# Layer 3 feed-forward: residual rows in sorted order, and routed tiles scattered straight to the output

### What does this kernel compute?

```python
logits = jnp.einsum('td,ed->te', x, router_w)
top_idx = jnp.argmax(logits, axis=-1)
score = jax.nn.sigmoid(jnp.max(logits, axis=-1))
onehot = jax.nn.one_hot(top_idx, n_experts, dtype=x.dtype)
xs = x * score[:, None]
g = jnp.einsum('td,edf->etf', xs, expert_gate)
u = jnp.einsum('td,edf->etf', xs, expert_up)
h = jax.nn.silu(g) * u
eo = jnp.einsum('etf,efd->etd', h, expert_down)
moe_out = jnp.einsum('te,etd->td', onehot, eo)
sh = jax.nn.silu(x @ shared_gate) * (x @ shared_up) @ shared_down
return (moe_out + sh).reshape(seq, bs, d)
...
x = x + jnp.tanh(g_ffn[3]) * _L3_ffn_ref(_layernorm(x, axis=-1), L3_ffn_router_w, ...)
```

### What was edited?

Residual rows of `x` (with the shared expert added) are scattered by the same slots to a new DRAM array `sorted_r`, which is zeroed beforehand, and fetched in one DMA as `rest`, 23 tiles in the sorted order. VectorE multiplies each routed tile by the gate and adds its `rest` tile. Tiles 0 to 7 (`EARLY3` = 8) are only multiplied as they come out of PSUM, and `rest` is added to tile j after tile j + 8 was done. GpSimd scatters the finished rows by token number straight to the output, whose array now has spare rows behind it that the host cuts off. The load back of `expert_y`, the final VectorE pass and the four stores are gone.

```diff
--- before.py
+++ after.py
@@ -57,6 +57,7 @@
 C3 = E3 * F3 // P
 CS3 = F3 // P
 R3 = NT + E3 - 1
+EARLY3 = 8
 NG = 4
 GROUPS = [(g * R3 // NG, (g + 1) * R3 // NG) for g in range(NG)]
 
@@ -122,7 +123,7 @@
     k.zero = sb("zero", [P, D + 1])
 
     k.sorted_x = nc.dram_tensor("sorted_x", (R3 * P, D + 1), f32).ap()
-    k.expert_y = nc.dram_tensor("expert_y", (NTOK + R3 * P, D), f32).ap()
+    k.sorted_r = nc.dram_tensor("sorted_r", (R3 * P, D), f32).ap()
     k.combine = nc.dram_tensor("combine", (E0, NTOK), f32).ap()
     k.negb = sb("negb", [P, S], bf16)
     k.work = sb("work", [P, 6, W])
@@ -143,7 +144,6 @@
     k.sorted_zero = k.sem("sorted_zero")
     k.hi_done, k.lo_pool, k.lo_dve = (k.sem(n) for n in ("tables_hi", "tables_lo_pool", "tables_lo_dve"))
     k.stored = k.sem("stored")
-    k.x_final = k.sem("x_final")
     k.pool_ln = k.sem("pool_ln")
     return k
 
@@ -1065,6 +1065,7 @@
                 sp.dma_start(col["all_" + pack], k.ins[pack]).then_inc(k.loaded[pack], 16)
             sp.wait_ge(k.zero_done, 1)
             sp.dma_start(k.sorted_x.rearrange("(r p) d -> p r d", p=P), k.zero[:, None, :].broadcast_to([P, R3, D + 1])).then_inc(k.sorted_zero, 16)
+            sp.dma_start(k.sorted_r.rearrange("(r p) d -> p r d", p=P), k.zero[:, None, 0:D].broadcast_to([P, R3, D])).then_inc(k.sorted_zero, 16)
             for pack in ("sh3", "ga3", "up3", "dn3"):
                 sp.dma_start(col["all_" + pack], k.ins[pack]).then_inc(k.loaded[pack], 16)
 
@@ -2247,8 +2248,7 @@
     row_done = k.sem("row3")
     scattered = k.sem("scattered3")
     fetched = [k.sem(f"fetched3_{g}") for g in range(NG)]
-    returned = k.sem("returned3")
-    back_done = [k.sem(f"back3_{q}") for q in range(NQ)]
+    moved, rest_loaded, summed = k.sem("moved3"), k.sem("rest_loaded3"), k.sem("summed3")
     xT_bank, xT_done, gu_bank, silu_done, h_done, hT_bank, hT_done, y_bank, y_done = (k.sem(n) for n in (
         "r3_xT_bank", "r3_xT", "r3_gu_bank", "r3_silu", "r3_h", "r3_hT_bank", "r3_hT", "r3_y_bank", "r3_y"))
     D1 = D + 1
@@ -2258,7 +2258,7 @@
     xs = flat[:, 0:NT * D1].rearrange("p (t d) -> p t d", t=NT)
     rows = flat[:, NT * D1:(NT + R3) * D1].rearrange("p (r d) -> p r d", r=R3)
     small = k.arena[:, 6, :]
-    back = k.arena[:, 7, :].rearrange("p (t d) -> p t d", t=NT)
+    rest = flat[:, 4 * NTOK + 2 * W:][:, 0:R3 * D].rearrange("p (r d) -> p r d", r=R3)
     at = [0]
 
     def room(n):
@@ -2287,28 +2287,25 @@
                 if g == 0:
                     sp.wait_ge(scattered, 16 * NT)
                 sp.dma_start(rows[:, a:b, :], k.sorted_x.rearrange("(r p) d -> p r d", p=P)[:, a:b, :]).then_inc(fetched[g], 16)
-            sp.wait_ge(returned, 16 * R3)
-            for q in range(NQ):
-                a, b = q * TQ, (q + 1) * TQ
-                sp.dma_start(back[:, a:b, :], k.expert_y[0:NTOK, :].rearrange("(t p) d -> p t d", p=P)[:, a:b, :]).then_inc(back_done[q], 16)
-            for q in range(NQ):
-                a, b = q * TQ, (q + 1) * TQ
-                sp.wait_ge(k.x_final, q + 1)
-                sp.dma_start(k.out[:, a:b, :], k.x[:, a:b, :]).then_inc(k.stored, 16)
-            sp.wait_ge(k.stored, 16 * NQ)
+            sp.wait_ge(moved, 16 * NT)
+            sp.dma_start(rest, k.sorted_r.rearrange("(r p) d -> p r d", p=P)).then_inc(rest_loaded, 16)
+            sp.wait_ge(k.stored, 16 * R3)
 
         @block.gpsimd
         def _(pool):
             norm_gpsimd(k, pool, 5)
-            pool.wait_ge(k.sorted_zero, 16)
+            pool.wait_ge(k.sorted_zero, 32)
             pool.wait_ge(slot_done, 1)
             for t in range(NT):
                 pool.wait_ge(xs_done, t // TQ + 1)
                 nc.gpsimd.indirect_dma_start(k.sorted_x, bass.IndirectOffsetOnAxis(slot[:, t:t + 1], 0), xs[:, t, :], None).then_inc(scattered, 16)
+            for t in range(NT):
+                pool.wait_ge(s.x, t // TQ + 1)
+                nc.gpsimd.indirect_dma_start(k.sorted_r, bass.IndirectOffsetOnAxis(slot[:, t:t + 1], 0), k.x[:, t, :], None).then_inc(moved, 16)
             pool.wait_ge(row_done, 1)
             for r in range(R3):
-                pool.wait_ge(y_done, r + 1)
-                nc.gpsimd.indirect_dma_start(k.expert_y, bass.IndirectOffsetOnAxis(y_row[:, r:r + 1], 0), rows[:, r, 0:D], None).then_inc(returned, 16)
+                pool.wait_ge(*((summed, r + 1) if r < EARLY3 else (y_done, r + 1)))
+                nc.gpsimd.indirect_dma_start(k.out, bass.IndirectOffsetOnAxis(y_row[:, r:r + 1], 0), rows[:, r, 0:D], None).then_inc(k.stored, 16)
 
         @block.scalar
         def _(act):
@@ -2395,9 +2392,20 @@
             own(V.tensor_tensor(place_f, place_f, rows[:, :, D], ALU.add))
             V.tensor_scalar(y_row, place_f, 1.0, None, ALU.subtract).then_inc(row_done, 1)
 
+            gate = k.tg[:, 7:8]
+
             def out(i):
                 dve.wait_ge(y_bank, i + 1)
-                V.tensor_copy(rows[:, i, 0:D], out_bank[i % 2][:, 0:P]).then_inc(y_done, 1)
+                if i < EARLY3:
+                    V.tensor_scalar(rows[:, i, 0:D], out_bank[i % 2][:, 0:P], gate, None, ALU.mult).then_inc(y_done, 1)
+                    return
+                if i == EARLY3:
+                    dve.wait_ge(rest_loaded, 16)
+                V.scalar_tensor_tensor(rows[:, i, 0:D], out_bank[i % 2][:, 0:P], gate, rest[:, i, :], ALU.mult, ALU.add).then_inc(y_done, 1)
+                j = i - EARLY3
+                if j < EARLY3:
+                    dve.wait_ge(y_done, j + 1)
+                    V.tensor_tensor(rows[:, j, 0:D], rows[:, j, 0:D], rest[:, j, :], ALU.add).then_inc(summed, 1)
 
             def transposed(i):
                 dve.wait_ge(hT_bank, i + 1)
@@ -2417,11 +2425,6 @@
             transposed(R3 - 1)
             out(R3 - 2)
             out(R3 - 1)
-            for q in range(NQ):
-                a, b = q * TQ, (q + 1) * TQ
-                dve.wait_ge(s.x, q + 1)
-                dve.wait_ge(back_done[q], 16)
-                V.scalar_tensor_tensor(k.x[:, a:b, :], back[:, a:b, :], k.tg[:, 7:8], k.x[:, a:b, :], ALU.mult, ALU.add).then_inc(k.x_final, 1)
 
         @block.tensor
         def _(pe):
@@ -2601,7 +2604,7 @@
     nc = bacc.Bacc("TRN2", target_bir_lowering=False, num_devices=1)
     ins = {n: nc.dram_tensor(n + "_dram", v.shape, mybir.dt.from_np(v.dtype), kind="ExternalInput").ap()
            for n, v in arrays.items()}
-    out = nc.dram_tensor("out_dram", (P, NT, D), mybir.dt.float32, kind="ExternalOutput").ap()
+    out = nc.dram_tensor("out_dram", (NTOK + R3 * P, D), mybir.dt.float32, kind="ExternalOutput").ap()
     program(nc, ins, out)
     r = run_bass_kernel_spmd(nc, [{n + "_dram": v for n, v in arrays.items()}], core_ids=[0])
-    return r.results[0]["out_dram"].transpose(1, 0, 2).reshape(B, S, D)
+    return r.results[0]["out_dram"][:NTOK].reshape(B, S, D)
```

### Where does the old version spend its time?

How to read it: one execution, slowest core, us unless ns; L and a number is a source line. 1 busy time by engine, 2 the same in 40 slices (tenths; PEclk the granted TensorE clock), 3 DMA queues, 4 the chain that set the end, 5 groups by cost and what they waited for, 6 DMA issues and landing times. The chain is left out here.

```text
span 832.0 us, 10622 instructions
## 1 busy us (share of the span) xinstructions
PE 634.7 (76%) x3344; PEld 469.4 (56%) x3348; DVE 545.2 (66%) x1428; ACT 373.4 (45%) x674; POOL 346.7 (42%) x394
## 2 busy tenths in 40 slices
PE   6848969999999966999946897498614526478893
PEld 5636648888888854677643346365402415343682
DVE  5575636666666648589659676549889877663353
ACT  4564335555555524365423554434548633322230
POOL 5877026666666660001936003765130060316252
PEclk9966989999999968799967997589957657669797
DMA  9000064454344259000000000200000000001213
GB/s 342 39 2 0 1 139 130 128 126 130 126 127 127 89 199 259 2 1 1 2 0 1 1 1 1 51 1 1 1 0 0 1 1 2 1 6 61 72 39 124
DMA packets 31560, 48.53 MB, mean 58 GB/s; under 512 B 7904, under 2 KB 16224, under 8 KB 30480
## 3 DMA queue, kind: packets, MB, share of 16 engines
q1 hardware_dynamic: 30256, 45.28, 18.8%
q0 software_dynamic: 1248, 2.57, 1.0%
HBM read 42.57 MB, written 5.26 MB: 57 GB/s over the span
## 5 line engine op out<-in xcount | busy, mean ns | idle before, releaser
L502 POOL TENSOR_TENSOR act_lo<-w_dn,act_hi 128x512 fp32r<-128x512 f32 x88 | 114.0, 1295 | 99.7 <-ACT act_hi L568 99.7
L724 DVE TENSOR_TENSOR work<-bank,w_ga 128x512 f32<-128x512 f32 x88 | 60.9, 692 | 75.0 <-PE bank L332 62.2
L568 ACT CAST act_hi<-w_dn 128x512 fp32r<-128x512 f32 x88 | 54.6, 621 | 89.9 <-DVE w_dn L733 89.9
L733 DVE TENSOR_TENSOR w_dn<-bank,work 128x512 f32<-128x512 f32 x88 | 59.8, 680 | 0.0
L251 ACT ACTIVATE h<-x,shift,rstd 128x128 f32<-128x128 f32 x72 | 30.3, 483 | 58.3 <-POOL shift L242 58.3
L237 POOL TENSOR_SCALAR shift<-mv 128x4 f32<-128x4 f32 x24 | 7.0, 290 | 118.6 <-DVE mv L218 117.1
L575 ACT ACTIVATE bank<-bank 128x512 f32<-128x512 f32 x88 | 51.1, 580 | 2.8 <-PE bank L332 1.5
L1516 PE MATMUL bank<-w_p,arena 128*128 128x512 f32 x96 | 45.8, 629 | 2.0 <-ACT arena L1442 1.7
L1055 PEld LDWEIGHTS bank<-arena,work 128*128 128x128 f32 x256 | 32.3, 197 | 20.8 <-ACT work L1032 20.2
L330 PE MATMUL bank<-hT_hi,hi_gate 128*128 128x512 f32 x88 | 35.8, 407 | 6.5 <-DVE w_dn L733 5.9
L1279 PE MATMUL bank<-arena 128*128 128x512 f32 x64 | 36.3, 655 | 2.9 <-DVE arena L1168 1.5
(11 more groups left out here) (437 smaller groups left out, 1786.5 us busy)
## 6 DMA issues: line engine op xcount, KB each, us to landing
w_ga<-combine SPq DMA_DIRECT2D x32, 256.0 KB, 3.3
w_ga<-combine SPq DMA_DIRECT2D x16, 224.0 KB, 3.1
w_ga<-combine SPq DMA_DIRECT2D x16, 192.0 KB, 3.0
w_ga<-combine SPq DMA_DIRECT2D x16, 160.0 KB, 2.9
w_ga<-combine SPq DMA_DIRECT2D x16, 128.0 KB, 2.9
w_ga<-combine SPq DMA_DIRECT2D x16, 96.0 KB, 2.6
w_p<-p_dram SPq DMA_DIRECT2D x1, 1536.0 KB, 8.8
sorted_x<-zero SPq DMA_DIRECT2D x1, 1483.5 KB, 22.0
```

The lines of the kernel that those rows point to most:

```text
L502: G.tensor_tensor(act_lo[:, i % 3, :], act3[:, i % 3, :], act_hi[:, i % 3, :], ALU.subtract).then_inc(lo_done, 1)
L568: nc.scalar.copy(act_hi[:, i % 3, :], act3[:, i % 3, :]).then_inc(hi_done, 1)
L724: V.tensor_tensor(prod[:, i % 4, :], ups[i % 3][:, :], wb[:, i % NB, :], ALU.mult).then_inc(prod_done, 1)
L733: V.tensor_tensor(act3[:, i % 3, :], gates[i % 3][:, :], prod[:, i % 4, :], ALU.mult).then_inc(act_done, 1)
```

### How fast was the old version?

| what | value |
|---|---|
| device time, median of 3 runs | 832.38 us (831.9 to 833.95) |
| profiled execution, its own time | 833.95 us |
| span of the profiled execution | 832.0 us |
| PE busy | 634.7 us (76%) |
| DVE busy | 545.2 us (66%) |
| ACT busy | 373.4 us (45%) |
| POOL busy | 346.7 us (42%) |
| mean granted TensorE clock | 0.84 |
| DMA moved | 48.53 MB, 58 GB/s over the span |

### What was predicted before the run?

TensorE paces the loop at about 1.8 us a routed tile; the end moves from the load back to GpSimd's queue. Terms: -1.2 + 0.5 + 0.2 = -0.5 us; forecast 831.9 us, no measurable change, range 829.5 to 835.5.

### Faster or slower?

About level: a run takes 0.35% more time than it did.

The changed kernel takes 835.34 us (median of 9 runs, 834.32 to 837.6), the kernel before 831.92 us (median of 9, 830.71 to 833.95). The ratio is 1.0035, with a 95% interval of 1.0018 to 1.0051: slower by about 3 us, where no measurable change had been forecast. The profiled execution of the changed kernel took 835.34 us, with a span of 833.5 us against 832.0 us before.

What follows compares the result with a forecast made beforehand.

Steps and rivals of the forecast that it cites:

- the end after the last landing: Kernel's end: last scatter lands at 830.5 us, span ends near 830.8, 1.2 us earlier than before.
- the sum of the prediction: Whole kernel: -1.2 us from the earlier end, +0.5 and +0.2 us of losses, together -0.5 us.
- the 0.7 us of forecast losses: Last layer: 0.5 us delay of the sorted-row fetch, plus 0.2 us entered in the sum beside a 0 to 1 us stall.
- GpSimd's queue eats most of the gain: Output scatters: begin near 796.8 instead of 782.6 us; fifteen queue at 1.26 us each, the last starting at 828.2.
- residual scatters that share the DMA engines with the fetch of sorted rows: Fetch of sorted rows, 7.50 us: sharing DMA engines with the residual scatters was estimated to delay it 0.5 us.
- stall was set for the rest tiles at tile 8: VectorE at tile 8: `rest` lands at 795.5 to 797 us, when tile 8 wants it, stalling 0 to 1 us.
- The strongest rival: Tile 8: `rest` lands after 800 us, stalling VectorE and loop 4 us, giving 836 us; chance of slower overall 0.25.

### Why was the prediction wrong?

Forecast: 831.9 us, no measurable change. Measured: 835.34 us, with the ratio's interval, 1.0018 to 1.0051, wholly above 1.

**The main cause.** The change puts GpSimd's scatters at the very end of the kernel, and with them two things that the old tail (the load back, the VectorE pass and the stores behind the last scatter) had covered or done without: a queue of scatters that starts late, and GpSimd's DRAIN, the instruction at the end of the block that ends only some us after its last scatter. Counted on the two traces: the old tail from the last scatter's landing to the end was 9.5 us (822.5 to 832.0) and is gone. In its place the last scatter lands 7.0 us later (829.5 against 822.5 us), and the span ends not right there but 4.0 us after it (833.5): SyncE waits 3.3 us at the end barrier for GpSimd, whose DRAIN ends at 832.7 us, and the barrier itself takes the rest. 7.0 + 4.0 - 9.5 = +1.5 us of span, and +1.8 us in the length of the last layer.

**What the pair of traces leaves open.** The ratio says 2.9 us, with an interval of 1.5 to 4.2 us, and the medians differ by 3.4, so this pair lies at the low end. The trace of the kernel before had the longest fetch of sorted rows, 7.5 us against 6.1 to 6.8 in the five later traces, one of them without any residual scatters; with that 0.9 us set aside the layer lost 2.7 us. A second trace of the same loop, that with one more store behind it, had a layer 0.6 us longer because the load of the rest tiles came late. How often either happens, these single traces can't say. The first norm of the last layer began at 717.53 us after against 717.78 before, so the layers ahead, with the second zero fill among them, show no part in it in this pair of traces.

**The step that failed: the end after the last landing.** The prediction let the span end 0.3 us after the last scatter landed. It took 4.0 us. The price was to be had from the old trace. There the barrier alone took 0.9 us behind the last landing, and GpSimd's DRAIN ended 4.2 us after the start of the last scatter, 1.9 us after its landing; but that was hidden under the load back, and neither the chain of waits nor the timeline of busy engines shows it; only the instructions of the block's end do. The test: one more 256 KB store behind the last landing, which took 2.3 us, changed SyncE's wait at the barrier from 3.3 to 1.0 us, left the span's end 6.4 instead of 6.3 us behind the start of the last scatter, and changed the ratio only from 1.0035 to 1.0038. It is GpSimd that the end waits for. With 4.0 in place of 0.3 us the sum of the prediction, -0.5 us, becomes +3.2. That this is near the ratio's 2.9 is in part luck: in the trace the last scatter started 1.0 us earlier than forecast, and the 0.7 us of forecast losses did not come, which leaves the +1.5 us of span.

**Right: GpSimd's queue eats most of the gain.** That tile 0 waits for tile 8, that eight scatters follow the tiles, and that fifteen more queue behind at 1.26 us each held to about 1 us: the last scatter was forecast to start at 828.2 us and started at 827.19. The test: with the hold taken away and all 39 later scatters kept (the residual rows scattered to an array that nobody reads, and so left out of the output), the last one started at 818.69 us, the layer was 7.8 us shorter, and the kernel took 828.28 us, 0.9951 (0.9937 to 0.9965) of the kernel before. The sixteen residual scatters delayed the output by 0.5 us there at most (the last scatter started 101.8 us into the layer, against 101.4 in a run without residual scatters), since GpSimd, at 1.26 us a scatter, catches up with tiles that come each 1.8 us. With the 23 output scatters replaced by plain stores by SyncE under the same hold (rows left in the sorted order), the kernel took 823.62 us, 0.9891 (0.9862 to 0.992), and the layer was 12.8 us shorter than in the changed kernel: that is what issuing the output from GpSimd cost against plain stores, with the longer landing (2.3 against 1.6 us) in it.

**The same miss, seen from the tail: it was worth less than its length.** With the tail cut off and rows scattered straight to the output, with no gate and no residual work at all, the kernel took 825.95 us, 0.9917 (0.9889 to 0.9945). The layer was 7.8 us shorter, but 1.1 us of that is a last scatter that started earlier, with a fetch of the sorted rows that was 1.4 us shorter. The other 6.7 us are what the tail was worth, not its 9.5: GpSimd's DRAIN and the barrier keep the end 2.8 us behind the landing. The prediction credited 9.2, the 9.5 less its 0.3 us behind the landing. In the length of the layer as measured, the fetch in it: -7.8 for the tail, +1.7 for the residual scatters and what comes with them, +7.8 for the hold, in all +1.7 or 1.8 us.

**The forecast losses.** Half a us was set for residual scatters that share the DMA engines with the fetch of sorted rows. The fetch took 6.58 us in the chain, against 7.50 before, and 6.11 in a run without residual scatters: if they cost anything, it is within what it varies by. Up to 1 us of stall was set for the rest tiles at tile 8. In the trace of the changed kernel they landed 7.7 us after the issue at 787.1, at 794.8, and tile 8 was taken at 794.96 with no idle time: there was nothing to spare. In the trace with one more store at the end, with the same loop, the load took 9.0 us, tile 8 waited 1.15 us, and the last scatter started 0.6 us later into the layer. So such a stall can come, and 0 to 1 us was a fair size for it. The strongest rival, a load of the rest tiles that comes 4 us late, with 836 us, gave nearly the measured time by a stall of a size that no trace shows.

The Trainium skill, in its page "Perfetto Trace Analysis", section "DMA Instruction — SWDGE (GPSIMD)", says that the profiler ends such an instruction when the descriptors are written, not when the data has moved. The trace agrees in that the last scatter's slice ends at 828.15 us and its landing is seen at 829.5 us. The Trainium skill, in its page "VectorE: DVE Perf Modes", section "The DRAIN you can't avoid", speaks of a boilerplate DRAIN of about 12 ns on all five engines, from the preamble and postamble around a kernel. That figure must not be carried over to the DRAINs at the end of this kernel's own block: the trace has 7 ns for SyncE but 385 ns for VectorE, 412 ns for ScalarE and 14,432 ns for GpSimd, of which 4.6 us lie behind the end of its last instruction.

### What carries over to other kernels?

Before ending a kernel, or any block closed by a barrier, with indirect DMAs issued by GpSimd, look up GpSimd's DRAIN at that barrier and ask what hides it now: here SyncE stood 3.3 us at it behind the last landing once the tail over it was gone. Work removed behind a serial queue is worth only what the queue does not take back: fill GpSimd's queue as soon as tiles come, and do not hold the first scatters for the sake of a later operand, for at 1.26 us a scatter against 1.8 us a tile it recovers only half a us a tile. Issue from SyncE what needs no indices: here the same rows under the same hold were done 12.8 us sooner.

### What did the runs show of the hardware?

In these six traces the time from the start of the last scatter to the end of GpSimd's DRAIN goes with the number of scatters issued in the block, even when all but the last few had long landed. With 32 scatters (plain output stores) it was 777.0 + 12.6 - 785.9 = 3.7 us, with 39 (the kernel before) 819.0 + 5.4 - 820.2 = 4.2 us, and again 4.2 us in the run with rows straight to the output, with 55 (the changed kernel, with and without the extra store, and without the hold) 5.5 us each time. That is 1.8 us for 23 scatters more, about 0.08 us each, and a line through 32 and 55 meets 39. The spacing of the last scatters makes no difference: without the hold GpSimd kept pace with the tiles to the end, with it the last fifteen went back to back, and both have 5.5 us. The run without the hold (5.5 us) and that straight to the output (4.2 us) differ in the sixteen residual scatters, the last of which started 34.6 us before the last scatter of all, and in the load of rest tiles and VectorE's work on them. So it is likely, but not shown, that those sixteen still cost 1.3 us at the end. What GpSimd does in this time the traces do not show, and no run changed the number of scatters alone.
